# A new order of work on all engines, maxima two pairs ahead, and 32x32 blocks in the T and y products

**Profile.** The page is one execution under the profiler, slowest core; times in us unless marked ns, Lnnn a source line. Parts: engine busy times, 40 slices in busy tenths (PEclk is TensorE's granted clock), DMA queues, the critical chain, the costliest instruction groups (busy, mean ns, idle before and its releaser), DMA issues.

```text
span 218.5 us, 5147 instructions
## 1 busy us (share of the span) xinstructions
PE 164.8 (75%) x1824; PEld 111.6 (51%) x1824; DVE 132.3 (61%) x299; ACT 128.7 (59%) x529; POOL 107.0 (49%) x138
## 2 busy tenths in 40 slices
PE   0578147957895896999698968896989699898653
PEld 0345025634563654666475546563865457466332
DVE  0545333745245869557945796579474947887461
ACT  1100043736415768777867688778774879999901
POOL 2434420435607778556855686568474343615200
PEclk9999655785557999699969999999696959999999
DMA  6300686029805861892199219713870189000213
GB/s 208 107 3 0 116 220 250 3 23 198 252 22 73 199 221 23 201 256 112 22 204 258 109 19 197 224 57 56 200 224 15 22 187 274 13 3 5 91 66 131
DMA packets 9623, 26.57 MB, mean 122 GB/s; under 512 B 2459, under 2 KB 3326, under 8 KB 9598
## 3 DMA queue, kind: packets, MB, share of 16 engines
q1 hardware_dynamic: 8224, 25.57, 44.6%
q10 hardware_dynamic: 1374, 0.67, 1.2%
HBM read 9.06 MB, written 4.19 MB: 61 GB/s over the span
## 4 chain that ended last, share of the span: by engine, by line
PE 37%; DVE 20%; ACT 19%; DMA 8%; issue 7%; SPq 6%; POOL 2%; POOLq 0%; DVEq 0%
ACT e_sb L795 17%; PE acc L414 10%; DVE negmax L593 8%; PE bz L384 7%; PE s_bank L402 6%; PE bz L456 4%; SPq L272 3%; DVE t_sb L571 3%; DMA stack<-t_parts 3%; DMA xs<-x_rows 3%; PE bx L363 3%; DVE t_parts L588 3%; DMA k_sb<-consts 2%; PE by L393 2%; ACT yb L806 1%
## 5 line engine op out<-in xcount | busy, mean ns | idle before, releaser
L795 ACT ACTIVATE e_sb<-s_bank,negmax 128x256 f32<-128x256 f32 x256 | 117.8, 507 | 74.4 <-DVE negmax L593 74.0
L593 DVE TENSOR_REDUCE negmax<-s_bank 128x2 f32<-128x512 f32 x128 | 83.0, 676 | 10.4 <-PE s_bank L402 10.2
L402 PE MATMUL s_bank<-stack,wq_st 99*128 99x256 f32 x256 | 67.1, 361 | 23.6 <-ACT e_sb L795 16.3
L402 PEld LDWEIGHTS s_bank<-stack,wq_st 99*128 99x128 f32 x256 | 44.6, 213 | 45.2 <-issue 37.7
L795 ACT ACTIVATION_READ_ACCUMULATOR e_sb<-s_bank,negmax 128x1 f32 x256 | 60.8, 239 | 0.0
L414 PE MATMUL acc<-e_sb,recip 128*32 128x256 f32 x512 | 40.0, 437 | 7.4 <-DVE recip L599 6.7
L838 POOL TENSOR_TENSOR xc<-xs,nm 128x512 f32<-128x512 f32 x15 | 15.8, 1075 | 29.0 <-DVE nm L546 29.0
L894 POOL TENSOR_TENSOR t_parts<-t_sb,t_parts 128x1280 fp32r<-128x1280 f32 x7 | 20.2, 2888 | 20.0 <-DVE t_parts L588 20.0
L414 PEld LDWEIGHTS acc<-e_sb,recip 128*32 128x32 f32 x512 | 14.5, 118 | 20.3 <-DVE recip L599 10.3
L907 POOL TENSOR_TENSOR ws<-wo_sb,aT 128x1024 f32<-128x1024 f32 x7 | 13.4, 1910 | 19.0 <-DVE aT L609 19.0
L571 DVE SCALAR_TENSOR_TENSOR t_sb<-bk_sb,ssum,bz 128x256 f32<-128x256 f32 x30 | 12.8, 465 | 15.7 <-PE bz L384 15.7
(11 more groups left out here) (66 smaller groups left out, 146.6 us busy)
## 6 DMA issues: line engine op xcount, KB each, us to landing
stack<-t_parts SPq DMA_DIRECT2D x32, 256.0 KB, 4.8
xs<-x_rows SPq DMA_DIRECT2D x8, 512.0 KB, 5.9
stack<-t_parts SPq DMA_DIRECT2D x32, 128.0 KB, 4.7
xT<-x_cols SPq DMA_DIRECT2D x8, 512.0 KB, 5.2
y_cols<-yb SPq DMA_DIRECT2D x7, 512.0 KB, 3.2
y_cols<-yb_end SPq DMA_DIRECT2D x2, 256.0 KB, 2.0
stack<-t_parts SPq DMA_DIRECT2D x8, 32.0 KB
k_sb<-consts ACTq DMA_DIRECT2D x1, 235.5 KB, 4.7
```

The costliest lines, as they stand in the source:

```text
L402: mm = nc.tensor.matmul(s_bank[p % NS][:, CH * h:CH * h + CH], wq_st[:, P * h:P * h + P], stack[:, side, p % Q, p // Q, :], start=True, st ...
L593: nc.vector.tensor_reduce(negmax[:, p % NS, :], s_bank[p % NS][:, :].rearrange("p (h n) -> p h n", h=HC), op=ALU.max, axis=AX.X, negate=Tr ...
L795: last = nc.scalar.activation(e_sb[:, p % NE, h, :], s_bank[p % NS][:, CH * h:CH * h + CH], ACT.Exp, bias=negmax[:, p % NS, h:h + 1], accu ...
```

**Timings so far.**

| | before |
|---|---|
| time, median of 2 runs | 219.1 us (218.7 to 219.5) |
| time of the profiled execution | 220.47 us, span 218.5 us |
| mean granted TensorE clock | 0.867 of full speed |
| PE busy | 164.8 us (75%) |
| PEld busy | 111.6 us (51%) |
| VectorE (DVE) busy | 132.3 us (61%) |
| ScalarE (ACT) busy | 128.7 us (59%) |
| GpSimd (POOL) busy | 107.0 us (49%) |
| the chain that ended last | PE 37%, DVE 20%, ACT 19%, DMA 8%, issue 7%, SPq 6% |

**Task.**

```python
def _L0_conv_ref(x, Wq, bq, Wk, bk, Wv, bv, Wo, bo):
    Q = _mv_linear(x, Wq, bq)      # einsum('oc,bscm->bsom') + b, o = 256
    K = _mv_linear(x, Wk, bk)
    V = _mv_linear(x, Wv, bv)
    Vp = jnp.transpose(V, (0, 3, 1, 2))
    Kt = jnp.transpose(K, (0, 3, 1, 2))
    Qp = jnp.transpose(Q, (0, 3, 2, 1))
    QK = Qp @ Kt                                  # 256 x 256 for each (b, m)
    A = jax.nn.softmax(QK, axis=-1)
    out = jnp.einsum('bmcC,bmsC->bsCm', A, Vp)    # A enters by its column sums only
    return _mv_linear(out, Wo, bo)

def _gn(v, G=8, eps=1e-05):
    g = v.reshape(B_, H_, W_, G, C_ // G)
    m = jnp.mean(g, axis=(1, 2, 4), keepdims=True)
    s = jnp.var(g, axis=(1, 2, 4), keepdims=True)
    return ((g - m) / jnp.sqrt(s + eps)).reshape(v.shape)

x = x + _L0_conv_ref(_gn(x), ...)
```

**Modification.**

- The three slot tables become a chain of steps with an anchor slot for each element (`due`), with one small step in a slot; T of element j is finished in element j-2, and T of elements 0 and 1 before the first score.
- Maxima are taken two pairs ahead (LEAD 2).
- The T and y products use four 32x32 blocks on the diagonal in place of one 128x128 matrix, so `gblk` and `wblk` and the operations that made them are gone.
- The column sums of four pairs are split over two slots, and the reads of T into four steps.
- T's buffer, the final weights, the bias and the output buffer are doubled; y of an element is stored one element later.
- SyncE loads the rows of elements 0 to 3 first, then stacks T of 0 and 1.

```diff
+ANCHOR = {2: 7, 3: 22, 4: 36, **{j: M * (j - 2) + 3 for j in range(5, B)}}
+CHAIN = dict(
+    sum_rows=-19, mean=-16, gram=-11, variance=-6, t01_product=0, tb_product=3, t23_product=4,
+    sum_groups=-18, read_mean=-15, read_gram=-9, sum_diagonal=-8, read_variance=-5,
+    read_t0=1, read_t1=2, read_tb=4, read_t2=5, read_t3=6, high_part=7,
 )
-FIRST = dict(
-    t01_first=3, t23_first=5, tb_first=3, sum_rows_2=2, mean_2=3, column_sums=0, gram=7, variance=10,
-    sum_rows=11, mean=12, t01_product=13, tb_product=14, t23_product=15,
-    read_t01_first=4, read_t23_first=7, high_first=7, read_tb_first=6, sum_groups_2=2, read_mean_2=4, invert=0,
-    read_gram=7, sum_diagonal=8, read_variance=11, sum_groups=12, read_mean=13, read_t01=14, read_tb=15,
-    read_t23=15, high_part=15,
-)
-LAST = dict(
-    column_sums=0, a_columns=3, weights=8, y01_product=2, y23_product=6,
-    invert=0, read_acc=3, read_a=5, read_weights=11, read_y23=10,
-    read_y01=8,
-)
+EARLY = {
+    2: {**CHAIN, **dict(gram=-7, variance=-4, read_gram=-6, sum_diagonal=-5, read_variance=-3)},
+    3: {**CHAIN, **dict(sum_rows=-17, mean=-14, gram=-10, sum_groups=-16, read_mean=-13)},
+    4: {**CHAIN, **dict(sum_rows=-18, mean=-15, sum_groups=-17, read_mean=-14)},
+}
+OUT = dict(read_acc=3, a_columns=4, read_a=6, weights=12, read_weights=14,
+           y01_product=11, read_y01=12, y23_product=15)
+OUT_LAST = dict(read_acc=3, a_columns=4, read_a=5, weights=8, read_weights=10,
+                y01_product=1, read_y01=3, y23_product=2, read_y23=4,
+                y01_second=12, read_y01_second=13, y23_second=13, read_y23_second=14)
+def due(step, slot):
+    for j, anchor in ANCHOR.items():
+        if slot == anchor + EARLY.get(j, CHAIN)[step]:
+            return j
+    return None
...
-    LEAD = 1
+    LEAD = 2
     AHEAD = 3
...
-        yb = sb("yb", [P, T, S])
-        yb_end = sb("yb_end", [P, T, S])
+        wf = sb("wf", [P, 2, T, C])
+        beff = sb("beff", [P, 2, T])
+        yb = sb("yb", [P, 2, T, S])
...
-            load_rows(0)
-            load_rows(1)
-            stack_up(0, 0, first=True)
-            load_rows(2)
+                sp.dma_start(y_cols[j], yb[:, j % 2]).then_inc(y_stored[j % 2], 16)
+            for j in range(4):
+                load_rows(j)
+            stack_up(0)
+            stack_up(1)
             load_cols(0)
-            load_rows(3)
             for b in range(B):
-                if b + 1 < B:
-                    stack_up(b + 1, (b + 1) % 2)
-                    load_cols(b + 1)
+                if b >= 3:
+                    store(b - 3)
                 if b + 4 < B:
                     load_rows(b + 4)
-                if b >= 2:
-                    store(b - 2)
+                if b + 1 < B:
+                    load_cols(b + 1)
+                if b + 2 < B:
+                    stack_up(b + 2)
+            store(B - 3)
...
-            def t_product(j, first, done, dst=bz):
-                pe.wait_ge(gblk_done, j + 1)
+            def t_product(j, first, done, dst):
+                pe.wait_ge(gnorm_done, j + 1)
                 if first == 0:
+                    after(pe, t01_done, j)
                     after(pe, t23_done, j)
-                    after(pe, y23_read, j - 3)
+                    after(pe, y23_read, j - 4)
                 elif dst is bz:
                     pe.wait_ge(t01_done, j + 1)
                 for i in range(2):
-                    mm = nc.tensor.matmul(dst[:, CH * i:CH * i + CH],
-                                          gblk[:, first + i].rearrange("p q c -> p (q c)"), wk_sb[:, :],
-                                          start=True, stop=True)
+                    for q in range(Q):
+                        rows = slice(C * q, C * q + C)
+                        mm = nc.tensor.matmul(dst[rows, CH * i:CH * i + CH], gnorm[rows, first + i, :],
+                                              wk_sb[rows, :], start=True, stop=True)
                 mm.then_inc(done, 1)
...
-            def column_sums(b, t):
-                pe.wait_ge(inverted, T * b + t + 1)
-                if t == 0:
-                    after(pe, acc_read, b)
-                for h in range(HC):
-                    for q in range(Q):
-                        mm = nc.tensor.matmul(acc[C * q:C * q + C, 0:CH], recip[:, t, q, h, :],
-                                              e_sb[:, (Q * t + q) % NE, h, :],
-                                              start=(t == 0 and h == 0), stop=(t == T - 1 and h == HC - 1))
-                mm.then_inc(summed, 1)
+            def column_sums(b, t, h):
+                if h == 0:
+                    pe.wait_ge(inverted, T * b + t + 1)
+                    if t == 0:
+                        after(pe, acc_read, b)
+                for q in range(Q):
+                    mm = nc.tensor.matmul(acc[C * q:C * q + C, 0:CH], recip[:, t, q, h, :],
+                                          e_sb[:, (Q * t + q) % NE, h, :],
+                                          start=(t == 0 and h == 0), stop=(t == T - 1 and h == HC - 1))
+                if h == HC - 1:
+                    mm.then_inc(summed, 1)
...
                 for i in range(2):
-                    mm = nc.tensor.matmul(dst[:, S * i:S * i + S],
-                                          wblk[:, first + i].rearrange("p q c -> p (q c)"),
-                                          xcT[:, side, first + i, :], start=True, stop=True)
+                    for q in range(Q):
+                        rows = slice(C * q, C * q + C)
+                        mm = nc.tensor.matmul(dst[rows, S * i:S * i + S], wf[rows, j % 2, first + i, :],
+                                              xcT[rows, j % 2, first + i, :], start=True, stop=True)
                 mm.then_inc(done, 1)
...
             pe.wait_ge(k_loaded, 16)
             sum_rows(0)
             mean(0)
+            sum_rows(1)
             gram_of(0)
+            mean(1)
             variance(0)
-            sum_rows(1)
+            sum_rows(2)
             pe.wait_ge(w_loaded, 16 * 7)
-            t_product(0, 0, t01_mm)
-            mean(1)
+            t_product(0, 0, t01_mm, bz)
             tb_product(0)
-            t_product(0, 2, t23_mm, dst=s_bank[0])
+            t_product(0, 2, t23_mm, t23_bank(0))
             gram_of(1)
+            mean(2)
             variance(1)
+            t_product(1, 0, t01_mm, bz)
+            tb_product(1)
+            t_product(1, 2, t23_mm, t23_bank(1))
             pe.wait_ge(set_dve, 2)
             for p in range(AHEAD):
-                score(0, p, 0)
...
+            def read_t(j, t):
+                dve.wait_ge(t01_mm if t < 2 else t23_mm, j + 1)
+                dve.wait_ge(ssum_done, j + 1)
+                after(dve, parts_done, j - 1)
+                src = bz if t < 2 else t23_bank(j)
+                mm = nc.vector.scalar_tensor_tensor(t_sb[:, j % 2, t, :], bk_sb[:, :], ssum[:, t:t + 1],
+                                                    src[:, CH * (t % 2):CH * (t % 2) + CH], ALU.mult, ALU.add)
+                if t % 2 == 1:
+                    mm.then_inc(t01_done if t < 2 else t23_done, 1)
...
             def element(b):
-                first, last = b == 0, b == B - 1
-                at = slots(first, last)
-                sums, stat, nxt, out, fin = b + 3 < B, b + 2 < B, b + 1 < B, b >= 1, b >= 2
+                last = b == B - 1
+                at = OUT_LAST if last else OUT
                 for p in range(M):
+                    slot = M * b + p
                     if p + LEAD < M:
                         maximum(b, p + LEAD)
-                    elif nxt:
+                    elif not last:
                         maximum(b + 1, p + LEAD - M)
+                    if slot >= Q + 1 and p % Q == 1:
+                        n = (slot - Q - 1) // Q
+                        invert(n // T, n % T)
...
             sum_groups(0)
             read_mean(0)
             centre_first()
-            split_wq()
+            sum_groups(1)
             diagonal_first()
             read_gram(0)
             sum_diagonal(0)
+            read_mean(1)
             read_variance(0)
-            blocks_first()
-            sum_groups(1)
-            read_t(0, 0, t01_mm, t01_done)
-            read_mean(1)
+            scaled_first()
+            sum_groups(2)
+            split_wq()
             dve.wait_ge(set_pool, 1)
+            read_t(0, 0)
+            read_t(0, 1)
             read_tb(0)
-            read_t(0, 2, t23_mm, t23_done, src=s_bank[0])
+            read_t(0, 2)
+            read_t(0, 3)
             high_part(0)
+            read_gram(1)
             low_part_first()
-            read_gram(1)
             sum_diagonal(1)
             read_variance(1)
+            read_mean(2)
+            read_t(1, 0)
+            read_t(1, 1)
+            read_tb(1)
+            read_t(1, 2)
+            read_t(1, 3)
+            high_part(1)
             for p in range(LEAD):
...
```

(88 more changed lines are left out.)

360 lines of the change are left out of this document (130 added, 230 removed).

**Outcome.** New time over old: 0.8933, so faster.

The changed kernel takes 200.16 us (median of 11 runs, 195.8 to 209.96) against 221.81 us of the kernel before on the same chip (10 runs, 218.7 to 226.33): a ratio of 0.8933, 95% interval 0.8836 to 0.903. The profiled execution of that series was its slowest (209.96 us, mean granted clock 0.847), so the kernel was profiled again beside the experiments: 199.84 us, clock 0.914, and over four runs a ratio of 0.910 (0.892 to 0.929).

What follows compares the result with a forecast made beforehand. It took hand-overs between engines waiting in turn as the bound, then TensorE's own work after the change. From 219 us it took 16 for elements, 5 for the start, 1 for the tail, then added 4: 201 us, range 193 to 212.

Steps and rivals of the forecast that it cites:

- Steady elements, 22 to 19.7 us: Steady elements: 18.4 us of TensorE work plus about 1.3 us of gaps instead of 22 us; 16 us over seven elements.
- The lead of two pairs: Steady elements: maxima two pairs ahead, with one small step in a slot, should hide most hand-overs between engines; no separate size.
- The small steps: Steady elements: one small step in a slot, with two pairs of lead, should hide most hand-overs; no separate size.
- The start, 5 us net: Start: row load and late stacking of T for element 1 leave the chain, early T costs time; about 5 us net gain.
- The late stack of element 1: Start: the late stacking of T for element 1, 6.43 us, leaves the chain.
- The price of the early T: Start: T of element 1 now stands ahead of the first maxima and gives back an estimated 5 us.
- The load of rows: Start: the load of rows that blocked TensorE for 6.17 us leaves the chain.
- The tail, 1 us less: Tail: shorter by about 1 us, since one block operation goes.
- The 32x32 blocks cost TensorE the same: T and y products: 32x32 blocks cost TensorE about the same, as column sums run eight matmuls in 1.07 us.
- The 4 us added for hand-overs that stay: Whole kernel: 4 us added to the sum of 197 for hand-overs that stay, giving 201.
- The rival, 32x32 matmuls one after another at 3.4 us a product: T and y products: no side-by-side running, about 3.4 us each instead of 1.07, 230 us or more; slower outcome 0.06.

**Why the prediction was right in its sum, and where its steps were not.**

**The cause.** By the ratio of 0.8933 the kernel takes 10.7% less time (221.8 to 200.2 us by the medians), because the new order, as a whole, took the ring of waits between TensorE, VectorE and ScalarE apart: T of element 1 stands before the first score, and in the steady elements the places of the steps and their distances let TensorE work 18.7 of 19.1 us at full clock, where it worked 17.1 of 20.8. Elements 2 to 5 took 20.8 to 22.8 us each and take 18.2 to 19.6, and the second element starts 12.2 us earlier. That it is the combination is shown from both sides. With the new slots kept, but lead, step size and distances as before, the kernel took 207.3 us (ratio 0.944), an element 21.8 us at a clock of 0.92 and about 20.3 at full clock, and ScalarE waited 18.1 us for maxima in three elements. With the old slots kept and early T, lead of two and wider distances put in, it took 215.4 us (0.985), an element at full clock 20.4, and TensorE waited 11.0 us for reciprocals in three elements. One part alone moved little: the lead of two in the old order 214.2 against 220.1 us, the rows loaded first 220.5, the early T 220.9 against 221.4. Which of the new places counts was not tested one by one.

**The forecast.** 201 us was said and 200.2 measured, inside the range of 193 to 212. That it came so near is luck. The terms were 16 us for the elements, 5 for the start and 1 for the tail, less 4 added; the traces show 9.0, 12.2 and a tail 0.8 us longer. And the sum started from 219 us, while the kernel before took 221.8 in the longer series. The steps:

- *Steady elements, 22 to 19.7 us.* Right in mechanism: TensorE's own work became the bound, at 19.1 us. The 22 us with 18.4 us of work were a stretch longer than one element; at full clock an element took 20.8 us with 17.1 of work. The change added 1.6 us of work to it by the split steps and the small blocks (0.9 and 1.2 us less work without the one or the other), and left 0.4 us of gaps instead of 1.3. So an element gained 1.7 us at full clock, not 2.3. The 16 us were also counted over seven elements. Elements 1 to 6 gave 15.4 us, part of it clock; the last one grew from 15.4 us to 21.8. Two y products more fall into it: at full clock (the kernel with a lead of one) it takes 17.6 us with TensorE busy 15.89 instead of 12.98, and the rest is the low clock. This term failed most: with the last element, 9.0 us were won instead of 16.
- *The lead of two pairs* was named as what hides the hand-overs. It is not needed: with a lead of one the new order took 195.7 us. Of the 74.4 us that ScalarE sat idle, 23.3 were the wait for the first exponential, which no lead could hide. *The small steps* were named with it, and with whole column sums in one slot and the reads of T in pairs it took 193.5.
- *The start, 5 us net.* Mis-sized: the second element started 12.2 us earlier. The late stack of element 1 was taken as 6.43 us of landing, while the whole path of its T, from the products inside element 0 to the stack at 58.8 us, held the scores of element 1. The price of the early T was put at 5 us and was 2.6 to 3.3. The load of rows, 6.17 us on the chain, was no gain of its own: alone it left the time at 220.5 us, as the stack behind it still landed at 57.3. The early T alone, in the old order, started the second element 5.7 us earlier. The blocks count here too, which were put off the path: with 128x128 blocks in the new order it started at 53.7 us instead of 50.6. What gave the rest of the 12.2 us is open.
- *The tail, 1 us less.* Wrong in sign: from the last exponential to the end it is 12.7 to 13.1 us instead of 11.9. The block operation (0.70 us) is gone as forecast, but the last two products took 3.6 us at a clock of 0.54, where they had taken 2.0 at full clock.
- *The 32x32 blocks cost TensorE the same.* Wrong in size. At full clock, in the kernel before and then in the changed one:

```profile
143.78 1.13 PE L384 MATMUL bz<-wk_sb,gblk 128*128 128x256 f32 x4
144.56 0.59 PE L402 MATMUL s_bank<-stack,wq_st 99*128 99x256 f32 x2
```

```profile
109.27 1.07 PE L382 MATMUL bz<-wk_sb,gnorm 32*32 32x256 f32 x16
110.27 0.51 PE L404 MATMUL s_bank<-stack,wq_st 99*128 99x256 f32 x2
```

  From its start to that of the next matmul a product took 0.78 us and takes 1.00, four times in an element. The chain piece of 1.07 us, on which the forecast rested, goes to the end of the product, and the next matmul starts before that. With 128x128 blocks in the new order an element took 18.2 us instead of 19.1, but the whole kernel was not faster (200.85 us against 199.84 and 200.93 at the same mean clock of 0.914), as the block operations stand in the path of the start.
- *The 4 us added for hand-overs that stay* had no such hand-over behind them; they cancelled part of what the steady term promised too much, and the short start forecast balanced the last element and the tail.
- *The rival, 32x32 matmuls one after another at 3.4 us a product,* did not occur: eight of them, 0.42 to 0.47 us each in the mean, fit into 1.00 us. Its price did not add up either: four products at 3.4 us instead of 1.07 are 9.3 us in an element, so far more than the 230 us named.

The Trainium skill, TensorEngine Tiling (Array Packing), section Restrictions and Gotchas, says that row tiles write to different PSUM banks and that different ones cannot use the same bank at once. By that rule the rival would have come true, as the four row tiles of a product write one bank; the trace disagrees (1.00 us for eight matmuls), and the measurement decides.

**The clock's part.** At the two levels 0.5 and 1.0 a mean of 0.867 over 218.5 us means 58 us at the low one, 0.914 over 198.0 us means 34 us, and 0.954 over 190.8 us (whole column sums in one slot) 18 us. Elements 2 to 5 took 87.2 us before and 75.5 after. Had all four taken what element 4 took at full clock (20.8 us), it would have been 83.2; so of these 11.7 us an estimated 8 are waits that are gone and 4 are time at the low clock. The gain as a whole is not the clock's: on one chip, at mean clocks of 0.913 to 0.922, the kernel before took 217.8 to 222.2 us and the changed one 199.1 to 200.9. Why the clock was granted more often in the changed kernel's profiles is not settled. The old slots with early T, a lead of two and wider distances kept full clock through elements 2 to 5 with TensorE idle 4 us in each, while in the kernel before the clock fell for part of elements 2, 3 and 5 with 3.0 to 3.7 us of idle time in each.

**What to carry to other kernels.**

When engines wait for each other in a ring, taking one wait away uncovers the next; look at the distance between each result and its reader along the whole ring, and move them together. Once TensorE is the bound, count its time from start to start: splitting a step or cutting a matmul into small blocks then costs what it adds (0.22 us a product, about 0.9 us an element). Set against it what the change takes off a path elsewhere, as the block operations at the start. Put work into the last element only if it has room.

**What the runs showed of the hardware.**

The same program got very different clocks. In the slowest execution of the changed kernel TensorE fell to 1.2 GHz at 72.7 us and stayed there for 20 us while it was busy all the time; in the second profile it kept 2.4 GHz at the same place of the program. Stretches of 2 us of the slowest execution:

```profile
70.00:72.00 2.00, 1.18 (x14) 0.61 (x18) 2.00 (x6) 1.55 (x7) 0.46 (x1) 1.00 0.00 0
72.00:74.00 2.00, 2.00 (x18) 1.31 (x14) 1.64 (x6) 1.41 (x7) 2.00 (x1) 0.67 0.62 72
74.00:76.00 2.00, 2.00 (x18) 0.70 (x10) 1.66 (x5) 2.00 (x10) 1.84 (x4) 0.50 0.91 184
...
90.00:92.00 2.00, 2.00 (x74) 1.40 (x66) 0.48 (x1) 0.54 (x3) 0.00 (x0) 0.50 0.00 0
92.00:94.00 2.00, 2.00 (x20) 0.74 (x19) 1.47 (x4) 0.00 (x0) 0.22 (x1) 0.71 0.00 0
94.00:96.00 2.00, 2.00 (x28) 1.00 (x20) 2.00 (x4) 1.18 (x5) 0.90 (x2) 1.00 0.00 0
```

and of the second profile:

```profile
68.00:70.00 2.00, 1.07 (x38) 0.85 (x34) 2.00 (x6) 1.52 (x7) 0.44 (x1) 1.00 0.03 8
70.00:72.00 2.00, 2.00 (x22) 1.04 (x23) 2.00 (x5) 1.12 (x5) 1.36 (x1) 1.00 0.13 16
```

In the 2 us before the fall TensorE had stood idle for 0.8 us, and for 0.9 us where no fall came. The price is in the element: 26.7 us against 18.2. Fifteen runs of one program, in two series, so went from 195.8 to 209.96 us, at mean clocks from 0.947 to 0.847.

The Trainium skill, TensorE: Matmul & The Clock Gate, Part 1, says that the slow clock is the default and that activity releases it. The 20 us at the low level with TensorE busy throughout do not fit that simple reading, and the level returned at about 93 us without any change in how busy it was.
